# Splitting the first layer's row epilogue differently over VectorE, ScalarE and GpSimd in a two-layer graph attention kernel

## The diff under test

VectorE does the row addition right behind the inverse sums. GpSimd computes, for each normalisation, four 128 x 4 operations: variance plus epsilon, its power -1/2, mean times that, and the negative of it. ScalarE applies scale and shift tile by tile (8 activations of 128 x 128 a block), one behind each of eight pairs. The statistics of `h1` move from behind turn 2 to behind turn 3; transposes move from behind turn 4 to behind turn 5, and projections from behind turns 5 and 6 to behind turn 6 and into turn 7. The store of two source scores a row is removed, as are the waits for it.

```diff
             def epilogue0(n, blk, ahead):          # GpSimd
-                def inverse_deviations():
-                    chain(pool.tensor_tensor(ever[:, 0:TPB], es2[:, 0:TPB, 1], eps_t[:, 0:TPB], ALU.add))
-                    chain(pool.tensor_tensor(erstd[:, 0:TPB], ever[:, 0:TPB], neg_half[:, 0:TPB], ALU.pow))
+                def factors0(count):
+                    pool.wait_ge(es2_done, count)
+                    chain(pool.tensor_tensor(ever[:], es2[:, :, 1], eps_t[:, 0:TPB], ALU.add))
+                    chain(pool.tensor_tensor(erstd[:], ever[:], neg_half[:, 0:TPB], ALU.pow))
+                    chain(pool.tensor_tensor(emean[:], es2[:, :, 0], erstd[:], ALU.mult))
+                    pool.tensor_tensor(eshift[:], emean[:], neg_one[:], ALU.mult).then_inc(shift0_done, 1)
...
-                pool.wait_ge(rl_done, n)
-                chain(pool.tensor_tensor(ta0[:], oc[:, 0:TPB, 0:D], bc(rl[:, 0:TPB], TPB), ALU.mult))
-                pool.wait_ge(x_blk_in, n * 16)
-                link(pool.tensor_tensor(xb[:], ta0[:], xb[:], ALU.add), x1_done, n, True)
+                wait_here(pool, x1_done, n)
                 pool.dma_start(x1_t[...], two(xb[:])).then_inc(x1_out, 16)
                 if ahead:
                     cast_part(n + 1, 0)
-                pool.wait_ge(es2_done, n * (2 * TPB) - TPB)
-                inverse_deviations()
-                chain(pool.tensor_tensor(ta0[:], xb[:], bc(es2[:, 0:TPB, 0], TPB), ALU.subtract))
-                chain(pool.tensor_tensor(tb0[:], ta0[:], bc(erstd[:, 0:TPB], TPB), ALU.mult), True)
-                link(pool.tensor_scalar(hb[:], tb0[:], 0.0, None, ALU.max), h1_done, n, True)
+                factors0(n * (2 * TPB) - TPB)
+                if ahead:
+                    cast_part(n + 1, 1)
+                wait_here(pool, h1_done, n)
                 pool.dma_start(h1_t[...], two(hb[:])).then_inc(h1_out, 16)
                 if ahead:
-                    cast_part(n + 1, 1)
-                pool.wait_ge(es2_done, n * (2 * TPB))
-                inverse_deviations()
-                chain(pool.tensor_tensor(ta0[:], hb[:], bc(es2[:, 0:TPB, 0], TPB), ALU.subtract))
-                pool.tensor_tensor(tb0[:], ta0[:], bc(erstd[:, 0:TPB], TPB), ALU.mult).then_inc(ln_done, 1)
+                    cast_part(n + 1, 2)
+                factors0(n * (2 * TPB))
                 if ahead:
-                    cast_part(n + 1, 2)
-                    pool.wait_ge(h_cp, n * TPB - TPB + 1)
                     cast_part(n + 1, 3)
-                wait_here(pool, h_cp, n * TPB)
-                    pool.dma_start(a_d[ds(blk * P, P)], v1[...]).then_inc(a_out, 16)

+            def hidden(n, t):                      # ScalarE
+                if t == 0:
+                    act.wait_ge(shift0_done, 2 * n - 1)
+                    if n > 1:
+                        act.wait_ge(h1_out, (n - 1) * 16)
+                ins = act.activation(hb[:, t, :], xb[:, t, :], ACT.Relu, bias=eshift[:, t:t + 1],
+                                     scale=erstd[:, t:t + 1])
+                if t == TPB - 1:
+                    ins.then_inc(h1_done, 1)
+            def hidden_norm(n, t):                 # the same from hb to tb0, ACT.Identity, then ln_done
...
-                for i, (lo, hi) in enumerate(SEGS):
-                    repeat(act, lo, hi, lambda q: turn0(b, q))
-                    if i == 2:
-                        ep0_norm(b)
-                        next_rows(b)
-                    elif i in (3, 4):
-                        for t in ROWS_AT[i]:
-                            ep0_rows(b, t)
+                turn0(b, 1)
+                turn0(b, 2, beside={2: lambda: hidden(b, 0), 3: lambda: hidden(b, 1)})
+                turn0(b, 3, beside={0: lambda: hidden(b, 2), 1: lambda: hidden(b, 3)})
+                turn0(b, 4, beside={2: lambda: hidden_norm(b, 0), 3: lambda: hidden_norm(b, 1)})
+                turn0(b, 5, beside={0: lambda: hidden_norm(b, 2), 1: lambda: hidden_norm(b, 3)})
+                turn0(b, 6, beside={1: lambda: ep0_norm(b), 3: lambda: next_rows(b)})
+                turn0(b, 7, beside={0: lambda: ep0_rows(b, 0), 1: lambda: ep0_rows(b, 1),
+                                    3: lambda: (ep0_rows(b, 2), ep0_rows(b, 3))})

+            def add_rows0(n):                      # VectorE
+                dve.wait_ge(rl_done, n)
+                dve.wait_ge(x_blk_in, n * 16)
+                for t in range(TPB):
+                    ins = dve.scalar_tensor_tensor(out=xb[:, t, :], in0=oc[:, t, 0:D], scalar=rl[:, t:t + 1],
+                                                   in1=xb[:, t, :], op0=ALU.mult, op1=ALU.add)
+                ins.then_inc(x1_done, 1)
...
                 no_keys0(b)
-                for i, (lo, hi) in enumerate(SEGS):
-                    repeat(dve, lo, hi, lambda q: turn0(b, q))
-                    if i == 0:
-                        stats_x1(b)
-                    elif i == 1:
-                        stats_h1(b)
+                add_rows0(b)
+                turn0(b, 1)
+                stats_x1(b)
+                repeat(dve, 2, 4, lambda q: turn0(b, q))
+                stats_h1(b)
+                repeat(dve, 4, NQ, lambda q: turn0(b, q))

-                for i, (lo, hi) in enumerate(SEGS):   # TensorE
-                    repeat(pe, lo, hi, lambda q: turn0(b, q))
-                    if i == 2:
-                        ep0_T(b)
-                    elif i in (3, 4):
-                        for t in ROWS_AT[i]:
-                            ep0_rows(b, t)
+                repeat(pe, 1, 6, lambda q: turn0(b, q))
+                ep0_T(b)
+                turn0(b, 6)
+                ep0_rows(b, 0)
+                ep0_rows(b, 1)
+                turn0(b, 7, beside={2: lambda: (ep0_rows(b, 2), ep0_rows(b, 3))})
```

More of the change, by code:

```diff
@@ L36 @@
 DOWN = 1.0 - 2.0 ** -11
-SEGS = [(1, 2), (2, 3), (3, 5), (5, 6), (6, 7), (7, 8)]
-ROWS_AT = {3: (0, 1), 4: (2, 3)}
 def adj_prenorm_two_layers(nc, x, adj, beta, ff0_w, ff1_w, attn_w, g1, b1, g2, b2, out):
@@ L74, in adj_prenorm_two_layers @@
     HALF = TPB1 // 2
-    EP0 = 8
-    assert PRING == EBUF == UNR1 == UNR // 2 and D == P and K == 2 and N % BLK == 0 and SEGS[-1][1] == NQ
+    EP0 = 6
+    assert PRING == EBUF == UNR1 == UNR // 2 and D == P and K == 2 and N % BLK == 0
     x_t = x.rearrange("(c p s) d -> p c (s d)", p=P, s=2)
@@ L85, in adj_prenorm_two_layers @@
     h1_d = nc.dram_tensor("h1_scratch", [N, D], F32, kind="Internal").ap()
-    a_d = nc.dram_tensor("src_scratch", [NB * P, TPB, K], F32, kind="Internal").ap()
     w_d = nc.dram_tensor("weight_scratch", [K * NT // 2, 2 * P], F32, kind="Internal").ap()
@@ L169, in adj_prenorm_two_layers @@
         hb = sb("hb", [P, TPB, D])
-        ta0 = sb("ta0", [P, TPB, D])
         tb0 = sb("tb0", [P, TPB, D])
@@ L175, in adj_prenorm_two_layers @@
         erstd = sb("erstd", [P, TPB])
+        emean = sb("emean", [P, TPB])
+        neg_one = sb("neg_one", [P, TPB])
+        eshift = sb("eshift", [P, TPB])
         rl1 = sb("rl1", [P, KT])
@@ L262, in adj_prenorm_two_layers @@
         x_blk_in, x1_done, h1_done = sem("x_blk_in"), sem("x1_done"), sem("h1_done")
-        ep_chain = sem("ep_chain")
+        ep_chain, shift0_done = sem("ep_chain"), sem("shift0_done")
         es6_done, es2_done = sem("es6_done"), sem("es2_done")
@@ L266, in adj_prenorm_two_layers @@
         h_mm, h_cp = sem("h_mm"), sem("h_cp")
-        x1_out, h1_out, a_out = sem("x1_out"), sem("h1_out"), sem("a_out")
+        x1_out, h1_out = sem("x1_out"), sem("h1_out")
         bm_done, bm_T, bmx_done, bdiag_done, bmax_mm, bmax_done = (
@@ L411, in _ @@
             pool.memset(neg_half1[:], -0.5).then_inc(const_set, 1)
+            pool.memset(neg_one[:], -1.0).then_inc(const_set, 1)
             pool.wait_ge(ident_set, 1)
@@ L414, in _ @@
                                pattern=[[-1, P]], channel_multiplier=1).then_inc(ident_set, 1)
-            pool.wait_ge(const_set, 8)
+            pool.wait_ge(const_set, 9)
             def link(ins, s, value, carry=False):
@@ L459, in epilogue0, with chain @@
                 steps = [0]
-                def chain(ins, carry=False):
+                def chain(ins):
                     steps[0] += 1
-                    link(ins, ep_chain, (n - 1) * EP0 + steps[0], carry)
-                def inverse_deviations():
-                    chain(pool.tensor_tensor(ever[:, 0:TPB], es2[:, 0:TPB, 1], eps_t[:, 0:TPB], ALU.add))
-                    chain(pool.tensor_tensor(erstd[:, 0:TPB], ever[:, 0:TPB], neg_half[:, 0:TPB], ALU.pow))
+                    link(ins, ep_chain, (n - 1) * EP0 + steps[0])
+                def factors0(count):
[4 more added lines that the diff above has]
+                    pool.tensor_tensor(eshift[:], emean[:], neg_one[:], ALU.mult).then_inc(shift0_done, 1)
                 if ahead:
                     pool.wait_ge(cast_in, n * CPC * 16)
-                pool.wait_ge(rl_done, n)
```

(50 more changed lines are left out.)

## What the kernel has to compute

```python
h = maximum(layernorm(x), 0)
# layer 0
cos = beta * (h @ h.T) / (norm(h) @ norm(h).T + 1e-7)
x1  = x + softmax(cos + (1 - adj) * -1e9, axis=1) @ h
h1  = maximum(layernorm(x1), 0)
# layer 1 (K = 2 heads, i = 0, 1)
xn  = (h1 - mean(h1)) / sqrt(var(h1) + 1e-5) * g1 + b1
hh  = xn @ ff0_w[i].T                       # and two scores a row: hh @ attn_w[i, :c], hh @ attn_w[i, c:]
att = softmax(masked leaky_relu(s_src + s_dst), axis=1) @ hh + h1
out = x1 + sum_i elu(ln(att, g2, b2) @ ff1_w[i].T) / K
```

## The kernel as it stood

| | |
|---|---|
| three timed runs | 3093.89, 3093.01, 3093.86 us; median 3093.86 |
| profiled execution, time / span | 3094.16 us / 3092.3 us |
| TensorE, VectorE, ScalarE, GpSimd busy over the span | 95%, 88%, 49%, 17% |
| one block of layer 0 (363.41 to 455.32 us) | 91.91 us: TensorE 89.48, VectorE 84.02, ScalarE 71.48, GpSimd 27.47 busy, granted clock 1.00 |
| GpSimd in layer 0: L467 pow on 128 x 4 | 30 times, mean 1.90 us |
| GpSimd in layer 0: L466 addition on 128 x 4 | 30 times, mean 1.14 us |
| VectorE in layer 0: L859, 128 x 129, four in a row | 1.16 us for the four |

### Its profile

How to read it: one execution, slowest core, us unless ns; L and a number is a source line. 1 busy time by engine, 2 the same in 40 slices (tenths; PEclk the granted TensorE clock), 3 DMA queues, 4 the chain that set the end, 5 groups by cost and what they waited for, 6 DMA issues and landing times.

```text
span 3092.3 us, 96415 instructions
## 1 busy us (share of the span) xinstructions
PE 2927.6 (95%) x40717; PEld 2517.0 (81%) x40717; DVE 2730.3 (88%) x2726; ACT 1507.2 (49%) x2278; POOL 512.6 (17%) x460
## 2 busy tenths in 40 slices
PE   3999999999999999999959999999999999999994
PEld 3766777666677666677659999999999999999994
DVE  5899889999988999988979999989899998989992
ACT  6777777777777777777743020302112030210204
POOL 7033222333312333312210000000000000000000
PEclk7999999999999999999979999999999999999997
DMA  8867778877777878677222222323222223322220
GB/s 133 105 93 97 96 100 103 100 107 103 101 95 98 103 106 105 100 95 99 59 77 48 62 55 62 69 56 69 52 72 55 55 69 62 69 48 56 54 49 7
DMA packets 601363, 243.10 MB, mean 79 GB/s; under 512 B 545296, under 2 KB 562192, under 8 KB 601120
## 3 DMA queue, kind: packets, MB, share of 16 engines
q0 software_dynamic: 41376, 92.41, 25.8%
q1 hardware_dynamic: 538496, 138.71, 22.3%
q10 hardware_dynamic: 21248, 8.40, 1.4%
HBM read 293.87 MB, written 79.83 MB: 121 GB/s over the span
## 4 chain that ended last, share of the span: by engine, by line
PE 75%; DVE 15%; issue 3%; ACT 3%; POOL 2%; DMA 1%; SPq 0%; DVEq 0%; ACTq 0%; POOLq 0%
PE acc L1108 46%; PE acc L1093 14%; PE acc L1079 13%; DVE ep_sb L839 7%; DVE ep_sb L849 6%; ACT ep_sb L642 1%; PE aux L1169 1%; PE aux L1148 1%; DMA m_sb<-mask_scratch 1%; DVE oc L859 1%; PE aux L1158 1%; DVE es L798 0%; DMA mask_scratch<-in_adj_dram 0%; POOL v L441 0%; POOL rstd L431 0%
## 5 line engine op out<-in xcount | busy, mean ns | idle before, releaser
L1108 PE MATMUL acc<-v,ep_sb 128*128 (+1 forms) x24576 | 1417.0, 220 | 14.2 <-issue 14.2
L1108 PEld LDWEIGHTS acc<-v,ep_sb 128*128 128x128 f16 x24576 | 1414.6, 98 | 14.9 <-issue 14.6
L963 DVE SCALAR_TENSOR_TENSOR ep_sb<-v_raw,xT_hi,m_sb 128x1024 f32<-128x1024 f32 x1024 | 1257.7, 1281 | 101.4 <-PE acc L1108 97.0
L1093 PEld LDWEIGHTS acc<-v_raw,ep_sb 128*128 128x128 f16 x12288 | 737.6, 98 | 192.9 <-issue 61.9
L1093 PE MATMUL acc<-v_raw,ep_sb 128*128 128x129 f16 (+1 forms) x12288 | 794.1, 220 | 39.3 <-DVE ep_sb L839 39.1
L849 DVE TENSOR_TENSOR ep_sb<-ep_sb,m_sb 128x1024 f32<-128x1024 f32 x512 | 672.2, 1313 | 128.7 <-ACT ep_sb L642 126.0
L642 ACT ACTIVATE ep_sb<-acc,beta_n,beta_s 128x1024 f32<-128x1024 f32 x512 | 617.4, 1206 | 251.8 <-PE acc L1079 222.8
L839 DVE TENSOR_TENSOR ep_sb<-ep_sb 128x1024 f16<-128x1024 f32 x512 | 661.8, 1293 | 0.0
L650 ACT CAST ep_sb<-ep_sb 128x1024 f16<-128x1024 f32 x512 | 530.7, 1036 | 72.9 <-DVE ep_sb L849 67.9
L1079 PE MATMUL acc<-xT_hi,xT_lo 128*128 128x512 f16 x1024 | 388.4, 379 | 0.0
L1079 PE MATMUL acc<-xT_lo,xT_hi 128*128 128x512 f16 x1024 | 388.3, 379 | 0.0
(11 more groups left out here) (134 smaller groups left out, 1210.0 us busy)
## 6 DMA issues: line engine op xcount, KB each, us to landing
mask_scratch<-in_adj_dram POOLq DMA_DIRECT2D x64, 1024.0 KB, 15.5
v_raw<-weight_scratch POOLq DMA_DIRECT2D x8, 1024.0 KB, 7.2
v<-in_x_dram SPq DMA_DIRECT2D x8, 512.0 KB, 6.4
m_sb<-mask_scratch SPq DMA_TRANSPOSE x256, 4.2
xb<-in_x_dram ACTq DMA_DIRECT2D x16, 256.0 KB, 7.4
x_scratch<-xb POOLq DMA_DIRECT2D x16, 256.0 KB, 2.7
h_scratch<-hb POOLq DMA_DIRECT2D x16, 256.0 KB, 3.9
xT_hi<-h_scratch POOLq DMA_DIRECT2D x8, 512.0 KB, 5.2
```

The source lines that it names most:

```text
L963: ins = dve.scalar_tensor_tensor(out=p1[:, u, k, :], in0=w_pair[b % 2][:, k, :], scalar=c_pair[:, k, ds(jt, 1)], in1=mask_at(q, u), op0=AL ...
L1093: ins = pe.matmul(acc0(t), tile_columns(p_16[:, r, wh, s * BLK:(s + 1) * BLK], t), v0[:, ds((q * UNR + u) * (2 * VP) + vh * VP, VW)], star ...
L1108: ins = pe.matmul(acc1(i), p1_half[:, u, k, t * P:(t + 1) * P, 1 - wh], v1_16[:, ds(jt * 2 * HW + (2 * k + vh) * VP, VW)], start=(first an ...
```

## On the chip

The kernel now needs 1.7% more time.

| | before | after |
|---|---|---|
| median | 3093.88 us (3093.01 to 3095.07, 4 runs) | 3144.91 us (3139.84 to 3148.91, 4 runs) |
| ratio | | 1.0166, 95% interval 1.0153 to 1.0178: slower |
| profiled execution, time / span | 3094.16 / 3092.3 us | 3140.99 / 3139.4 us |
| VectorE busy, all of the span | 2730.3 us | 2664.3 us |
| ScalarE busy | 1507.2 us | 1543.9 us |

VectorE is busy for 66 us less and the kernel takes 51 us more. The page after, from its head, says where to look: a DMA has entered the chain of waits that ended last. It has 18% of that chain; before, the page gave it 1%.

What follows compares the result with a forecast made beforehand. TensorE was taken to set layer 0's pace wherever VectorE keeps up. Of 4.1 us lost a block, 3.5 were expected back in each of 15 blocks, 52 us: 3093.9 - 52 = 3042 us, range 3033 to 3060.

Steps and rivals of the forecast that it cites:

- GpSimd's large passes over 128 x 512 stretch VectorE's operations: Layer 0: beside a pass a VectorE pair operation takes 2.06 us, not 1.21; seven a block, stretched 5.7 us in all.
- VectorE's four added row additions and ScalarE's eight added tiles nearly fit: Layer 0, per block: additions cost VectorE about 1.15 us; tiles of 0.48 us go where ScalarE idles 0.43 us a pair.
- the floor of 87.8 us: Layer 0: the least time TensorE's steps allow a block, 32 x 2.67 + 2 x 0.93 + 0.45, against 91.9 us taken.
- The removed store was not waited for by the pairs: Layer 0: the pairs did not wait for the deleted store; no saving was given for it.
- The strongest way to be slower: ScalarE waits for GpSimd's factors, tiles delay exponentials: 7.6 us a block against 4.1 removed, 3146 us; slower at all 0.03.

## Review

### Why the prediction was wrong

The forecast was 3042 us (3033 to 3060) and faster; the kernel took 3144.91 us and was slower. The main cause: the four 1 MB casts of the next mask now start late and close together and run without a pause for some 47 us of each block. The mask transpose for turn 6 shares the DMA engines with them packet by packet and lands 38.9 us after its issue, where it took 8.8 us before. VectorE waited 6.2 us for it in the block read here, and 100.2 us for masks over layer 0. With nothing else changed but the fourth cast held back until the transposes, the kernel took 3044.41 us. With the four casts crowded in the same way in the kernel before, whose row work stayed on GpSimd, it took 3130.95 us instead of 3092.72.

- That GpSimd's large passes over 128 x 512 stretch VectorE's operations and cost the kernel before about 4 us a block: the stretching is right, and the price is borne out but not isolated. The stretched operations vanished from the trace with the passes, and the kernel without passes and with the fourth cast held gained 3.2 us a block (91.9 to 88.7). Seven passes put back into that kernel took it from 3044.4 to 3098.7 us and brought the stretched operations back, but there ScalarE also stood 32.8 us in all for factors that the passes had put off. The Trainium skill, "SBUF — State Buffer", section "Who interferes with whom", states that a VectorE instruction with two SBUF inputs contends with a GpSimd one that reads SBUF; by that rule, the trace agrees (2.06 us beside a pass, 1.21 alone).
- That VectorE's four added row additions and ScalarE's eight added tiles nearly fit: right. With the fourth cast held, a block takes 88.7 us against the floor of 87.8 us that the forecast had worked out for TensorE without waits, and the gain is 49.4 us (3093.8 - 3044.4) against 52 forecast.
- "The removed store was not waited for by the pairs": true of that store, but it was the only word on transfers. **This is the step that failed: the sum priced every engine and no DMA.** The casts of the kernel before left two pauses (383 to 388 and 413 to 420 us in the block read), and the mask loads came through in them; the diff closes both. It deletes the wait in front of the fourth cast, and between the first and the second it leaves only small operations, so that they follow each other after 5.1 us instead of 17.4. It also makes the first cast hang on when GpSimd notices VectorE's addition, behind a 128 x 1 operation that took 8.98 us. None of the three was asked about. In place of the nothing that the sum had for transfers, the runs showed 100.5 us, which holding the fourth cast takes away. A plain wait in place of that 128 x 1 operation, which starts the casts earlier, took the changed kernel to 3075.29 us. Letting go the fourth cast alone in the kernel before cost about 4 us, since its first pause stayed. The share of the second cast's move was not measured by itself.
- The size of the loss, against the kernel with the fourth cast held, is 6.7 us a block (100.5 / 15). In the block read, TensorE stood for 4.0 us (the last score matmul started at 428.06, the spacing is 0.22, the value matmuls started at 432.31). Its granted clock was 0.54 in the mean from 430.1 to 436.9 us, which is near the lower of its two levels (1.2 against 2.4 GHz): 24 value matmuls and six score matmuls took 5.1 us (432.31 to 437.45) instead of 2.67. That makes 4.0 + 2.5 = 6.5 us. The stretch in the trace after the change (us, busy of TensorE, weight loads, VectorE, ScalarE, GpSimd, then the granted clock, DMA share, GB/s):

```profile
430.10:436.90 6.80, 4.58 (x29) 3.33 (x30) 6.70 (x6) 3.75 (x4) 0.00 (x0) 0.54 0.46 102
```

The engine had started nothing since 428.06 us. "TensorE: Matmul & The Clock Gate" of the Trainium skill, Part 1, says that an idle array falls to half rate; the trace agrees.
- The strongest way to be slower was named as ScalarE held by factors and tiles, at 3146 us. The time came about 1 us from that, by chance: ScalarE idled before none of its tiles, and the kernel with the fourth cast held has all of them and is fast. A number that fits does not show its mechanism.
- That the mask load should crawl follows from a rule that could have been used: the Trainium skill, "DMA: Bandwidth & Descriptors", section "Queues, rings and completion order", says that each DMA engine takes turns between its queues one packet at a time. By that rule the trace agrees: 494 packets of the casts beside 495 of the mask load in 10 us.

### What to carry to other kernels

When a diff moves or removes a wait in front of a bulk DMA, write down when each bulk transfer starts and ends against the small loads that have a deadline, before adding up engine time: where queues share packet by packet, as they did here (494 beside 495), a load of many small packets crawls until the bulk pauses. A wait that looks like plain ordering can be the pacing of a queue, and so can computation that stands between two DMA issues on one engine. Once the new placement is known, one kernel that restores only the pacing tells an engine's cost from a queue's; a kernel that puts work back must put it where it delays nothing else, or it measures two things.

### What the runs showed of the hardware that was not expected

- Mask load against cast: one packet for one packet, about 500 in 10 us beside a cast and 4160 in 10 us alone, though the load's packets hold some 250 bytes and the cast's some 2,000.
- A GpSimd operation on 128 x 1 took 8.98 us in the middle of VectorE's back-to-back operations with two SBUF inputs (371.81 to 380.89 us) and ended as VectorE went over to statistics with one input. The other operation of this form in a block took 1.12. Why this one got in at none of the seven boundaries between those operations, while a 128 x 4 addition that started at 382.40 was done within 1.08 us, stays open. In the kernel before with its casts crowded, a 128 x 4 addition took 7.58 and 6.84 us in two blocks, and GpSimd's `hb` came 6.7 and 6.6 us late for VectorE.
- With a stall of TensorE of 4.0 us its granted clock went to the lower level, and layer 0 had 14 such stretches (81.9 us in all). With the fourth cast held there was one between 100 and 1,500 us (6.8 us), in the block in which VectorE waited 6.4 us for the mask.
